# GpSimd issues unit 1's first fills, and four prologue tasks move into steps of the first batch

### What is the reference?

```python
# x: (8, 224, 512) f32; ctx: (8, 750, 512) f32; HEADS = 16, D_K = 32
q = (queries @ Wq.T + bq).reshape(B, Nq, HEADS, D_K).transpose(0, 2, 1, 3)
k = (keys @ Wk.T + bk).reshape(B, Nk, HEADS, D_K).transpose(0, 2, 1, 3)
v = (values @ Wv.T + bv).reshape(B, Nk, HEADS, D_K).transpose(0, 2, 1, 3)
att = jnp.einsum('bhqd,bhkd->bhqk', q, k) / np.sqrt(D_K).astype(np.float32)
att = jax.nn.softmax(att, axis=-1)
out = jnp.einsum('bhqk,bhkd->bhqd', att, v)
out = out.transpose(0, 2, 1, 3).reshape(B, Nq, HEADS * D_K)
out = out @ Wo.T + bo
out = queries + out
mean = jnp.mean(out, axis=-1, keepdims=True)
var = jnp.var(out, axis=-1, keepdims=True)
out = (out - mean) / jnp.sqrt(var + 1e-05) * gamma + beta
```

### Which lines change?

The prologue loses four of its 35 tasks: Wo slices 1, 2 and 3 and the V projection 2. They become tasks of steps 9, 18, 20 and 1 of the first iteration, at which it has no other task. Wo is loaded in two halves; the second goes to the tile `y`, after the biases that lay there have been turned. GpSimd's queue issues the 16 copies of unit 1's first fill; SyncE issues all the others as before. SyncE also issues the load of the next context half ahead of unit 0's fill, and waits for the moved V projection before it lets the context tiles be overwritten.

```diff
--- before.py
+++ after.py
@@ -46,6 +46,7 @@
     EVEN = (((0, 0, 0),) * 2 + ((2, 0, 0),) * 6) * UNITS
     PIECES_IN = ((0, 0, 0), (0, 0, 0), (1, 1, 1), (1, 0, 0), (1, 1, 0), (1, 1, 1), (1, 0, 0), (1, 1, 0)) * UNITS
     AHEAD, INSIDE, BEHIND = range(3)
+    WO_HALF = DT // 2
     WARM_UP = 8
     KEEP_UP = 4
     MAX_SCALE = 1024.0
@@ -74,6 +75,7 @@
     LAST_READERS = {("ctxT", 2): ("V", 3), ("ctxT", 3): ("V", 4), ("ctxT", 4): ("V", 5), ("ctxT", 5): ("V", 5),
                     ("xT", 0): ("Q", 3), ("xT", 1): ("Q", 3)}
     OUTPUT = {18: ("O", 0), 20: ("O", 1)}
+    FIRST = {1: ("V", 2), 9: ("W", "o", 1), 18: ("W", "o", 2), 20: ("W", "o", 3)}
     LATE = {12: ("V", 0), 13: ("V", 1), 15: ("V", 2)}
     TASK_BANKS = 2
     IN_BANKS = (0, 1, 2, 4, 5, 7)
@@ -102,11 +104,10 @@
     assert UNIT + LOW_STEP < O_STEPS[0] and O_STEPS[1] < 2 * UNIT + HIGH_STEP
     STEP_OF = {t: s for s, t in {**OWN, **NEXT, **OUTPUT}.items()}
     SPLIT_KINDS = ("ctxT", "xT", "K", "Q", "W")
-    prologue = [("W", "k", 0)] + [("ctxT", i) for i in range(3)] + [("xT", 0), ("xT", 1), ("W", "k", 1), ("W", "k", 2), ("K", 0, 0),
-                ("K", 1, 0), ("W", "k", 3), ("ctxT", 3), ("ctxT", 4), ("ctxT", 5), ("K", 2, 0), ("W", "q", 0), ("W", "q", 1),
-                ("K", 0, 1), ("Q", 0), ("W", "q", 2), ("W", "q", 3), ("K", 1, 1), ("W", "v", 0), ("W", "v", 1), ("Q", 1),
-                ("W", "v", 2), ("W", "v", 3), ("K", 3, 0), ("W", "o", 0), ("V", 0), ("W", "o", 1), ("W", "o", 2), ("V", 1),
-                ("W", "o", 3), ("V", 2)]
+    prologue = [("W", "k", 0), ("ctxT", 0), ("ctxT", 1), ("ctxT", 2), ("xT", 0), ("xT", 1), ("W", "k", 1), ("W", "k", 2),
+                ("K", 0, 0), ("K", 1, 0), ("W", "k", 3), ("ctxT", 3), ("ctxT", 4), ("ctxT", 5), ("K", 2, 0), ("W", "q", 0),
+                ("W", "q", 1), ("K", 0, 1), ("Q", 0), ("W", "q", 2), ("W", "q", 3), ("K", 1, 1), ("W", "v", 0),
+                ("W", "v", 1), ("Q", 1), ("W", "v", 2), ("W", "v", 3), ("K", 3, 0), ("W", "o", 0), ("V", 0), ("V", 1)]
     PRO = len(prologue)
     PRO_BIASES = prologue.index(("K", 0, 0))
 
@@ -122,7 +123,7 @@
         known = isinstance(b, int)
         found = dict(OWN) if not known or b < B else {}
         found.update(NEXT if not known or b < LAST - 1 else EARLY if b == LAST - 1 else LATE if b == LAST else {})
-        found.update(OUTPUT if not known or b > 0 else {})
+        found.update(OUTPUT if not known or b > 0 else FIRST)
         return found
 
     def is_last(u):
@@ -159,10 +160,11 @@
 
         if isinstance(b, int):
             return PRO + sum(len(tasks_of(i)) for i in range(b))
-        return PRO - len(OUTPUT) + (len(OWN) + len(NEXT) + len(OUTPUT)) * b
+        return PRO + len(FIRST) - len(OUTPUT) + (len(OWN) + len(NEXT) + len(OUTPUT)) * b
 
     def splits_before(b):
-        return len([t for t in prologue if t[0] in SPLIT_KINDS]) + len([t for t in {**OWN, **NEXT}.values() if t[0] in SPLIT_KINDS]) * b
+        found = prologue + ([] if isinstance(b, int) and b == 0 else list(FIRST.values()))
+        return len([t for t in found if t[0] in SPLIT_KINDS]) + len([t for t in {**OWN, **NEXT}.values() if t[0] in SPLIT_KINDS]) * b
 
     def inputs_of(t):
 
@@ -248,6 +250,7 @@
         attn_parts = sb("attn_parts", [P, 2, UNITS, NQ], F16)
         resid = sb("resid", [P, 2, D])
         y = sb("y", [P, 2, D])
+        wo_in = (w_in[:, 3, 0:WO_HALF], y[:])
         stats = sb("stats", [P, 2, 6])
         mean_var = sb("mean_var", [P, 2, 2])
         var_eps = sb("var_eps", [P, 2])
@@ -264,10 +267,12 @@
         ctx_loaded, x_loaded = [sem(f"ctx_loaded{i}") for i in range(2)], sem("x_loaded")
         turned = {t: sem(f"{t[0]}{t[1]}_turned") for t in SPLIT_ORDER}
         token_high_saved, token_low_saved, split_seen = sem("token_high_saved"), sem("token_low_saved"), sem("split_seen")
-        w_loaded = {w: [sem(f"w{w}{f}_loaded") for f in range(DT if w == "k" else 1)] for w in "qkvo"}
+        w_loaded = {w: [sem(f"w{w}{f}_loaded") for f in range(DT if w == "k" else 1)] for w in "qkv"}
+        wo_loaded = [sem(f"wo{i}_loaded") for i in range(2)]
         bias_loaded, rows_loaded, bias_turned = sem("bias_loaded"), sem("rows_loaded"), sem("bias_turned")
         resid_loaded = sem("resid_loaded")
         stacked = [[sem(f"stacked{g}_{h}") for h in range(HG)] for g in range(UNITS)]
+        stacked_by_pool = [sem(f"stacked_by_pool{h}") for h in range(HG)]
         stored = sem("stored")
 
         scores_ready, maxima_turned, scoresT_ready = sem("scores_ready"), sem("maxima_turned"), sem("scoresT_ready")
@@ -402,6 +407,18 @@
             start = P * t[1]
             return of[:, :, :, start:start + padded_rows(t)]
 
+        def fill_stack(eng, g, filled):
+
+            for h in range(HG):
+                rows_of_h = slice(DK * h, DK * h + DK)
+                for r, (q_part, k_part) in enumerate(SPLIT_ROWS):
+                    to = slice(DK * r, DK * r + DK)
+                    if q_part != k_part:
+                        eng.dma_start(stacks[to, g, h, :], parts[rows_of_h, g, k_part, :]).then_inc(filled[h], DMA)
+                    else:
+                        eng.dma_start(stacks[to, g, h, Kc], parts[rows_of_h, g, k_part, Kc]).then_inc(filled[h], DMA)
+                        eng.dma_start(stacks[to, g, h, Qc], parts[rows_of_h, g, 1 - q_part, Qc]).then_inc(filled[h], DMA)
+
         block = stack.enter_context(nc.Block())
 
 
@@ -430,26 +447,18 @@
             def load_resid(b):
                 sp.dma_start(resid[0:QP], dram(x, b).rearrange("(q p) d -> p q d", p=QP)).then_inc(resid_loaded, DMA)
 
-            def fill_stack(g):
-
-                for h in range(HG):
-                    rows_of_h = slice(DK * h, DK * h + DK)
-                    for r, (q_part, k_part) in enumerate(SPLIT_ROWS):
-                        to = slice(DK * r, DK * r + DK)
-                        if q_part != k_part:
-                            sp.dma_start(stacks[to, g, h, :], parts[rows_of_h, g, k_part, :]).then_inc(stacked[g][h], DMA)
-                        else:
-                            sp.dma_start(stacks[to, g, h, Kc], parts[rows_of_h, g, k_part, Kc]).then_inc(stacked[g][h], DMA)
-                            sp.dma_start(stacks[to, g, h, Qc], parts[rows_of_h, g, 1 - q_part, Qc]).then_inc(stacked[g][h], DMA)
-
             def store(b, q):
                 sp.dma_start(dram(out, b).rearrange("(q p) d -> p q d", p=QP)[:, q], y[0:QP, q]).then_inc(stored, DMA)
 
             def load_w(w, W):
-                sp.dma_start(w_in[:, "qkvo".index(w)], W.rearrange("(t p) d -> p t d", p=P)).then_inc(w_loaded[w][0], DMA)
+                sp.dma_start(w_in[:, "qkv".index(w)], W.rearrange("(t p) d -> p t d", p=P)).then_inc(w_loaded[w][0], DMA)
+
+            def load_wo_half(half):
+                rows_in = Wo[P * WO_HALF * half:P * WO_HALF * (half + 1)].rearrange("(t p) d -> p t d", p=P)
+                sp.dma_start(wo_in[half], rows_in).then_inc(wo_loaded[half], DMA)
 
             def load_wk_rows(f):
-                sp.dma_start(w_in[:, "qkvo".index("k"), f], Wk[P * f:P * f + P]).then_inc(w_loaded["k"][f], DMA)
+                sp.dma_start(w_in[:, "qkv".index("k"), f], Wk[P * f:P * f + P]).then_inc(w_loaded["k"][f], DMA)
 
             load_wk_rows(0)
             load_ctx(0, 0)
@@ -461,15 +470,15 @@
             load_ctx(0, 1)
             load_w("q", Wq)
             load_w("v", Wv)
-            load_w("o", Wo)
+            load_wo_half(0)
+            sp.wait_ge(bias_turned, 1)
+            load_wo_half(1)
             sp.wait_ge(task_saved, prologue.index(("Q", 0)) + 1)
-            fill_stack(0)
             load_ctx(1, 0)
+            fill_stack(sp, 0, stacked[0])
             load_x(1)
             for name, v in (("gamma", gamma), ("beta", beta), ("bo", bo)):
                 sp.dma_start(rows[name][0:QP], v.partition_broadcast(QP)).then_inc(rows_loaded, DMA)
-            sp.wait_ge(task_saved, prologue.index(("Q", 1)) + 1)
-            fill_stack(1)
             load_resid(0)
 
             def iteration(b, parity):
@@ -482,12 +491,14 @@
 
 
 
+                moved_readers = max((place + 1 for s, (t, place, _) in tasks.items() if isinstance(b, int) and b == 0 and s in FIRST and t[0] == "V"), default=0)
+
                 def wait_split(t):
                     sp.wait_ge(token_low_saved, len(SPLIT_ORDER) * b + split_place(t)[0] + 1)
 
                 def turn_when_free(t):
 
-                    sp.wait_ge(task_ready, after(LAST_READERS[t]) if t in LAST_READERS else before)
+                    sp.wait_ge(task_ready, after(LAST_READERS[t]) if t in LAST_READERS else before + moved_readers)
                     sp.sem_inc(split_seen, 1)
                     wait_split(t)
                     sp.sem_inc(split_seen, 1)
@@ -503,7 +514,7 @@
                 more_loads = has_next(b) and not (isinstance(b, int) and b == LAST - 1)
                 def fill(g, *kinds):
                     sp.wait_ge(task_saved, after(*kinds))
```

(20 more changed lines are left out.)

### What did one profiled run look like?

One profiled execution on the slowest core, in us unless ns is written; L12 is line 12 of the kernel. 1 busy time (PEld: TensorE's weight loads), 2 busy tenths in 40 slices (PEclk: granted clock), 3 DMA queues, 4 the chain that ended last, 5 costly groups with the idle time before them and its releaser, 6 DMA issues.

```text
span 645.9 us, 14825 instructions
## 1 busy us (share of the span) xinstructions
PE 620.4 (96%) x5217; PEld 423.6 (66%) x5217; DVE 476.4 (74%) x680; ACT 352.0 (54%) x673; POOL 459.5 (71%) x443
## 2 busy tenths in 40 slices
PE   9989999999999998999999999999999999999994
PEld 8756676666766675666766667666667666665542
DVE  4677677777777586766787777866887788765895
ACT  4524566565565465554655645654565666543661
POOL 9401686975978589485888849786787888866852
PEclk9999999999999999999999999999999999999998
DMA  8367532653256513745037632385237531330010
GB/s 303 118 179 163 143 91 69 128 140 76 63 113 147 132 52 86 153 98 152 20 85 169 144 78 53 100 151 136 58 87 161 105 65 44 104 80 20 2 59 28
DMA packets 96021, 67.09 MB, mean 104 GB/s; under 512 B 69892, under 2 KB 82192, under 8 KB 95952
## 3 DMA queue, kind: packets, MB, share of 16 engines
q1 hardware_dynamic: 95952, 66.16, 42.7%
HBM read 24.52 MB, written 3.67 MB: 44 GB/s over the span
## 4 chain that ended last, share of the span: by engine, by line
PE 80%; DVE 10%; POOL 4%; ACT 3%; issue 2%; POOLq 0%; ACTq 0%; DVEq 0%
PE ps_task L599 36%; PE ps_scores L610 11%; PE ps_task L650 10%; PE ps_scoresT L634 9%; PE ps_task L558 6%; DVE top L916 3%; POOL pair_sums L1024 2%; PE ps_task L676 2%; PE ps_scores L599 2%; DVE attn_sums L923 1%; ACT probsT L797 1%; DVE attn_parts L938 1%; POOL head_sums L1032 1%; POOL head_sums L1029 1%; PE ps_scores L578 1%
## 5 line engine op out<-in xcount | busy, mean ns | idle before, releaser
L797 ACT ACTIVATE probsT<-ps_scoresT 125x448 f32<-125x448 f32 x384 | 204.1, 546 | 197.6 <-PE ps_scoresT L634 182.6
L916 DVE TENSOR_REDUCE top<-ps_scores 112x1 f32<-112x750 f32 x256 | 235.7, 928 | 85.7 <-PE ps_scores L610 84.6
L1024 POOL TENSOR_TENSOR pair_sums<-probsT 125x672 f32<-125x672 f32 x122 | 201.3, 1650 | 114.5 <-ACT probsT L797 105.9
L634 PE MATMUL ps_scoresT<-stacks 100*125 100x224 f16 x768 | 134.8, 261 | 1.7 <-ACT probsT L797 1.1
L599 PE MATMUL ps_task<-wvT,ctxT 128*125 128x512 f16 x564 | 134.9, 379 | 0.9 <-DVE parts L873 0.9
L599 PE MATMUL ps_task<-ctxT,wkT 128*128 128x375 f16 x708 | 131.7, 324 | 0.1
L610 PE MATMUL ps_scores<-stacks 96*112 96x512 f16 (+1 forms) x512 | 126.5, 329 | 4.7 <-DVE top L916 2.6
L634 PEld LDWEIGHTS ps_scoresT<-stacks 100*125 100x125 f16 x768 | 93.6, 137 | 40.9 <-ACT probsT L797 6.4
L1029 POOL TENSOR_TENSOR head_sums<-pair_sums 125x224 f32<-125x224 f32 x122 | 89.5, 733 | 10.4
L1032 POOL TENSOR_TENSOR head_sums<-head_sums,pair_sums 125x224 f32<-125x224 f32 x122 | 89.7, 736 | 9.6
L599 PEld LDWEIGHTS ps_task<-wvT,ctxT 128*125 128x125 f16 x564 | 73.3, 136 | 33.7 <-DVE parts L873 1.1
(11 more groups left out here) (100 smaller groups left out, 524.1 us busy)
## 6 DMA issues: line engine op xcount, KB each, us to landing
stacks<-parts SPq DMA_DIRECT2D x256, 60.9 KB, 2.0
ctx_in<-in_ctx SPq DMA_DIRECT2D x8, 768.0 KB, 5.3
stacks<-parts SPq DMA_DIRECT2D x128, 46.9 KB, 2.0
resid<-in_x SPq DMA_DIRECT2D x8, 448.0 KB, 3.9
ctx_in<-in_ctx SPq DMA_DIRECT2D x7, 512.0 KB
out_y<-y SPq DMA_DIRECT2D x16, 224.0 KB, 2.3
x_in<-in_x SPq DMA_DIRECT2D x8, 256.0 KB, 3.0
stacks<-parts SPq DMA_DIRECT2D x128, 14.0 KB, 1.8
```

The lines of the kernel that those rows point to most:

```text
L634: last = nc.tensor.matmul(ps_scoresT[0:KP, piece % 2, NQ * i:NQ * i + NQ], stacks[:, g, h, KP * k:KP * k + KP], stacks[:, g, h, Qc], start ...
L797: nc.scalar.activation(probsT[0:KP, g % 2, h, 2 * j:2 * j + 2, :].rearrange("p k q -> p (k q)"), ps_scoresT[0:KP, piece % 2, 0:2 * NQ], AC ...
L916: nc.vector.tensor_reduce(top[0:QP, g % 2, HG * q + h:HG * q + h + 1], ps_scores[0:QP, s % RING, 0:NK], AX.X, ALU.max).then_inc(top_ready, 1)
L1024: nc.gpsimd.tensor_tensor(pair_sums[0:KP], probsT[0:KP, g % 2, h, 0:3, :], probsT[0:KP, g % 2, h, 3:6, :], ALU.add).then_inc(pair_sums_rea ...
```

### How long did it take before?

| what | value |
| --- | --- |
| measured time, median of 3 runs | 647.87 us (647.38 to 648.42) |
| the profiled execution: its time, its span | 647.85 us, 645.9 us |
| TensorE matmul (PE) busy | 620.4 us, 96% of the span |
| TensorE weight load (PEld) busy | 423.6 us, 66% |
| VectorE (DVE) busy | 476.4 us, 74% |
| ScalarE (ACT) busy | 352.0 us, 54% |
| GpSimd (POOL) busy | 459.5 us, 71% |
| share of PE in the chain that ended last | 80% |

### What did the forecast say?

TensorE was taken to bound the kernel around the change; a prologue 3.2 us shorter, less 0.8 us in step 1 and 0.5 us in steps 9, 18 and 20, gained 1.9 us, giving 646.0 us, range 644.4 to 647.7 us.

### Did it help?

About level: a run takes 0.41% less time than it did.

With the change the kernel takes 644.81 us (median of 12 runs, 643.2 to 646.2), against 647.45 us for the kernel before in runs beside them: ratio 0.9959, 95% interval 0.9947 to 0.9970, or 1.9 to 3.4 us less. The profiled execution took 645.35 us, with a span of 643.4 us. In a later batch one of 23 executions of the kernel before took 2227.88 us and is left out of the comparisons.

A forecast was written before the change was run, and what follows sets the result against it.

The forecast's parts named there:

- the sum: Whole change: prologue 3.2 us shorter, less 0.8 us in step 1 and 0.5 us in later steps, 1.9 us gained.
- the mechanism: Tasks moved out of the full prologue fill TensorE's idle time in later steps, less what new waits cost.
- the place of the fill: Unit 1's fills leave SyncE's queue, said to be off the chain, for GpSimd, which waits 21.0 us there; no cost counted.
- new wait of 0.8 us: Prologue's end: first scores wait for VectorE's copy of V 1 in score bank 0, 0.8 us against some 0.1 us before.
- The V projection in step 1: Step 1: adds 2.60 us and fills the 1.78 us TensorE lost waiting for VectorE, net cost 0.8 us.
- Wo slice 1 in step 9: Step 9: its 0.44 us counted as hidden in the 0.88 us that TensorE loses in 50:60.
- Slices 2 and 3 in steps 18 and 20: Steps 18 and 20: 0.4 us hidden in waits for ScalarE; net cost of all three slices 0.5 us.
- prologue term: Prologue's end: 3.92 us of moved tasks less the new wait for V 1's copy, about 3.2 us earlier.
- V term: Step 1: the moved V projection's net cost, 0.8 us.
- The shift: Rest of the kernel: TensorE stays the limit, so the gain should reach the end.
- The danger that was named: Step 8: GpSimd's copies issue slowly or land late, TensorE waits some 3 us, about 649.3 us; chance of slower 0.07.

### Why was the prediction right, and the step that it missed?

The prediction was 646.0 us (644.4 to 647.7), from a sum of 1.9 us gained; measured were 644.81 us and 2.6 us gained. The direction, the size of the sum and the mechanism hold. One step, that the place of the fill does not matter, is wrong.

**The main cause.** TensorE was the limit, and it idled in the first steps of the first batch while it waited for VectorE. Work taken out of the full prologue and put there costs little: the V projection takes TensorE 2.60 us, and in step 1 it cost 0.34 us. It is the main part of the gain. To leave out how the start of the kernel falls out in one execution, the schedules are compared from the start of the first K projection to the moment at which the maxima of the third unit of four heads are saved (in step 24 of the first batch). Moved alone (with the new issuer of the fill) the V projection brings that moment forward by 1.30 us, and the time from 647.79 to 645.57 us. The idle time of TensorE between 40 and 50 us goes from 1.78 us to none. With the three Wo slices moved too the schedule gains 1.98 us, in both profiles of the changed kernel. The slices moved alone gain nothing (647.86 against 647.79 us): the wait at the prologue's end takes 0.95 us of their 1.32 us, and steps 18 and 20 take 0.62 us. Behind a V projection that pays that wait anyway, they add 0.68 us (1.98 - 1.30).

**The terms of the sum.** The prologue was to end 3.2 us earlier, the 3.92 us of the four tasks less a new wait of 0.8 us: the last V projection now lies in one of the PSUM banks of the scores, and the first scores wait for VectorE's copy of it, against 0.1 us lost before. Measured from the first K projection it was 2.95 us (28.49 to 25.54 us). The trace shows the wait as 0.78 us, but with the order of the prologue's six PSUM banks rotated, so that this projection lies in a task bank, for which the scores do not wait, the first scores came 0.95 us sooner. With that price the sum is 3.92 - 0.95 = 2.97 us, as measured. The wait costs more than its gap, as TensorE otherwise starts a group of matmuls 0.16 us before the recorded end of the group ahead. And nothing was lost at this place before: there the first scores started at 39.40 us, right behind the projection, and only the task behind them lost 0.15 us to VectorE's copy. Of the 0.95 us 0.67 us are still there at the third unit.

The V projection in step 1 was to cost 0.8 us, its 2.60 us less the 1.78 us that TensorE idled between 40 and 50 us, and cost 0.34 us. So 2.26 us were hidden. The idle time before was three gaps, and with the lost overlap of 0.16 us for each they come to 1.78 + 3 x 0.16 = 2.26 us. This is an estimate from the timeline; no run took the gaps apart.

Wo slice 1 in step 9 was to be hidden, and was (0.01 us). Slices 2 and 3 in steps 18 and 20 were to cost 0.5 us and cost 0.62 us: TensorE waits for ScalarE's exponentials there, and the saving of a slice stands between two of them, as the chain of waits of the changed kernel shows (start us, us, what):

```profile
75.18 0.54 ACT probsT L818
75.72 0.49 ACT woT L792
76.21 0.42 ACT attn_sums L826
76.64 0.46 ACT probsT L818
```

With the V projection moved alone the stretch from the second to the third unit's maxima took 15.86 us, as before (15.87 us), and with the slices moved 16.49 us. In all 2.95 - 0.34 - 0.01 - 0.62 = 1.98 us, against 1.9 us forecast. That the sum came so close is in part luck: a prologue term 0.25 us too high and a V term some 0.5 us too high in cost nearly cancelled. The shift was to reach the end. Counted from the first K projection it stays at 1.98 us up to 230 us in both profiles, is 1.46 and 1.87 us behind the turn of the loop near 250 us, and 1.47 and 1.90 us at the last unit's maxima.

**The step that failed.** The prediction held that SyncE's queue was not on the chain and that moving unit 1's fill to GpSimd was neutral, and looked for a danger only in GpSimd's issues. The chain of before did not run through SyncE. But with the four tasks moved and the fill left with SyncE the kernel took 646.47 us, 2.5 us more than the whole change beside it (643.94 us), and in its profile the chain runs through SyncE's issues. SyncE then issues the fill up to 47.0 us and only at 50.7 us the load of the next context; ScalarE, which now reaches its cast of that context 3 us earlier, waits 3.56 us for it, TensorE waits 1.46 us for ScalarE's exponentials, and the granted clock of TensorE falls to half for a while (0.83 as the mean of 60 to 70 us). The new issuer of the fill and the new loads without the moved tasks give nothing (647.17 against 647.48 us). But the fill's move is what lets the shorter prologue count: with GpSimd issuing, the same load leaves at 44.1 us. The forecast of the sum was right only because the change contained this part.

**The danger that was named** did not come: GpSimd needed 0.50 us for an issue, not the 1.5 us that would have hurt, and was through with all 16 at 35.8 us, well ahead of the scores that need them. (Its price follows from the prediction's own terms as 646.0 + 3 = 649.0 us, not 649.3 us.)

**What the time gained beyond the schedule.** 2.6 us was measured (interval 1.9 to 3.4 us), and 3.5 us when the same kernel ran again, where the schedule explains 1.9 to 2.0 us. The kernel's loop turns near 250 us and TensorE idles there for 2.1 to 2.6 us; behind it the granted clock falls to half in five of the eight profiles taken, which costs 1.4 to 1.7 us. Both profiles of the changed kernel have the fall. The mean granted clock of each run shows how often such falls come: 10 of 18 runs of the changed kernel are at 0.996 or more, and take 643.8 us (median); of the kernel before 3 of 37, and they take 645.7 us. The others take 645.7 us after and 647.6 us before. In each group the change gains 1.9 us (one of the groups has only three runs), and the rest of the measured gain is that more of its runs escape a fall. Why they do is open: the share is 3 of 6 with the banks rotated and 4 of 12 with the fill, the load order and the halves of Wo changed but no task moved, yet 1 of 5 with only the V projection moved, and no run changed the turn of the loop by itself.

### What carries over to other kernels?

Where one engine is full in a prologue and idles in the first steps of the main loop, price the move of a task as its duration, less the new wait that the last prologue task leaves (which bank or buffer does it hold, and who must release it?), less what is not hidden at its new place. Then ask of every queue that is off the chain how far ahead of its reader it runs: a gain of 3 us for the compute engines is a loss of 3 us of slack for each load issued behind a long row of copies, and a part of a change that is neutral by itself can be what makes the other part pay. Compare traces from an event behind the start, and follow the lead unit by unit, before one difference of spans is given to the code.

### What did the runs show of the hardware?

- A wait of TensorE costs some 0.16 us more than the gap that the trace shows, as TensorE otherwise starts a group of matmuls that much before the recorded (modelled) end of the one ahead: a wait recorded as 0.78 us was worth 0.95 us when it was taken away.
- An idle time of TensorE costs more still when the clock falls behind it: with the tasks moved and the fill left on SyncE, 1.46 us of waiting for ScalarE was followed by a stretch at the lower clock (granted clock 0.83 over 60 to 70 us), and unit 1 took 3.7 us longer than in the whole change.
- After an idle time of 2.1 to 2.6 us, at the turn of the loop, the clock fell in five of eight profiles and stayed at 1.00 in three; the two units around it took 40.0 to 40.5 us with the fall and 38.5 us without. Two of those three had a fall elsewhere, near 62 us and near 617 us.
- How long the slow start of TensorE lasted moved what follows by up to 1.25 us (first K projection at 9.67 to 10.92 us), also between two executions of the same kernel. Those two, 1.11 us apart at the start, ended with the same span of 643.4 us, so the start cannot simply be subtracted from a span.
- GpSimd issued a copy between tiles in 0.50 us, SyncE in 0.59 us, and the copies landed after 2.3 and 2.4 us.
